# Largest entries of a weight across the partitions: a TensorE product with the identity in place of a GpSimd reduction

## The diff under test

TensorE multiplies the two columns of maxima, each broadcast along the free axis, with the identity: every partition of the result then holds the 128 maxima in a row. VectorE takes the maximum along the row. The GpSimd reductions are gone (25: 24 weights and the router). In the steps, the products stand ahead of the down tiles, the maxima and the scales stand after the sum `c21`, and in step 1 the last sums of ScalarE stand behind the copy of the up part.

```diff
-            def weight_reduced(m):
-                par, w = m // 3 % 2, m % 3
-                pool.wait_ge(w_am, 2 * m + 2)
-                nc.gpsimd.partition_all_reduce(am_all[:, par, w, :], am[:, par, w, :], P, ABSMAX).then_inc(w_am_all, 1)
...
+        def weights_of_step(s):
+            e, odd = s // 2, s % 2
+            if s == 1:
+                return [3]
+            return ([] if odd else [3 * e + 2]) + ([3 * (e + 1) + odd] if e + 1 < E else [])
...
+        def ps_largest(m):
+            if m < 3:
+                return bank[6][:, 0:2 * P]
+            return bank[7][:, 0:2 * P] if m % 3 == 2 else bank[7][:, 2 * P:4 * P]
...
@@ ScalarE, the steps
                     if s == 1:
+                        weight_scaled(3)
                         quarters_high(3)
                         sums_high(3)
                     weight_scaled(m)
                     quarters_high(m)
-                    sums_high(m)
+                    if s > 1:
+                        sums_high(m)
                 p1_copy(2 * s + 1)
+                if s == 1:
+                    sums_high(4)
...
@@ VectorE
-                largest = am_all[:, slot, w, 0:1]
-                nc.vector.scalar_tensor_tensor(largest, largest, TINY, am_all[:, slot, w, 1:2], ALU.max, ALU.max) \
-                    .then_inc(scaling, 1)
+                largest = am_all[:, slot, sl]
+                nc.vector.tensor_scalar(largest, largest, TINY, None, ALU.max).then_inc(scaling, 1)
...
+            def read_largest(m):
+
+                slot, w = (m // 3 % 2, m % 3) if m >= 0 else (ROUTER, 0)
+                both = m > 2 and m % 3 == 2 and m < 3 * E - 1
+                dve.wait_ge(am_mm, largest_turn(m) + (1 if both else 0))
+                nc.vector.tensor_reduce(am_all[:, slot, w:w + 1], ps_largest(m), AX.X, ALU.max).then_inc(am_read, 1)
...
+                if i == 1:
+                    read_largest(0)
+                if i == 4:
+                    read_largest(1)
...
             u2(0)
+            read_largest(2)
             weight_scale(2)
...
-                if e and not odd:
-                    weight_scale(3 * e + 2)
                 c22(n)
...
                 c21(n)
                 if s == 1:
                     route_mix()
-                elif e + 1 < E:
-                    weight_scale(m)
+                for other in weights_of_step(s):
+                    read_largest(other)
+                for other in weights_of_step(s):
+                    weight_scale(other)
                 coefficients(s - 1)
...
@@ TensorE
+            def largest(m):
+
+                slot, w = (m // 3 % 2, m % 3) if m >= 0 else (ROUTER, 0)
+                if m >= 0:
+                    pe.wait_ge(w_am, 2 * m + 2)
+                    pe.wait_ge(am_read, largest_turn(m) - (2 if m >= 6 and m % 3 == 0 else 1))
+                else:
+                    pe.wait_ge(wr_am, 2)
+                for n in range(2):
+                    last = nc.tensor.matmul(ps_largest(m)[:, n * P:(n + 1) * P],
+                                            am[:, slot, w, n:n + 1].broadcast_to([P, P]), ident[:], start=True, stop=True)
+                last.then_inc(am_mm, 1)
...
@@ TensorE, down(s, tiles)
+                for other in weights_of_step(s + 1) if tiles[0] == 0 and s + 1 < STEPS else []:
+                    if s:
+                        pe.wait_ge(combined, s * TPS)
+                    largest(other)
                 for d in tiles:
...
+                    if d == 1:
+                        for other in weights_of_step(s + 1)[-1:] if s + 1 < STEPS else []:
+                            pe.wait_ge(am_read, largest_turn(other))
+                    if s == 0 and d == 5:
+                        pe.wait_ge(combined, 4)
+                        largest(4)
+                        pe.wait_ge(am_read, largest_turn(4))
...
@@ TensorE, attention
                 if i == 0:
                     transpose_weights(1)
+                    largest(-1)
+                if i == 1:
+                    largest(0)
+                if i == 4:
+                    pe.wait_ge(tx_ready, 3)
+                    largest(1)
...
             p6(0)
+            pe.wait_ge(tx_ready, NB)
+            largest(2)
```

More of the change, by code:

```diff
@@ L12 @@
 AX = mybir.AxisListType
-ABSMAX = bass.bass_isa.ReduceOp.absmax
 P = 128
@@ L149, in build @@
         am = sb("am", [P, 3, 3, 2])
-        am_all = sb("am_all", [P, 3, 3, 2])
+        am_all = sb("am_all", [P, 3, 3])
         pow2 = sb("pow2", [P, 3, 3])
@@ L234, in build @@
         wr_am = sem("wr_am")
-        wr_am_all = sem("wr_am_all")
+        am_mm = sem("am_mm")
+        am_read = sem("am_read")
         wr_scaling = sem("wr_scaling")
@@ L246, in build @@
         w_am = sem("w_am")
-        w_am_all = sem("w_am_all")
         w_scaling = sem("w_scaling")
@@ L305, in gate_bufs, with largest_turn @@
             return order
+        def weights_of_step(s):
[3 more added lines that the diff above has]
+            return ([] if odd else [3 * e + 2]) + ([3 * (e + 1) + odd] if e + 1 < E else [])
         def quarter(of, i, j):
             return of[:, 2 * j:2 * j + 2, i * TB:(i + 1) * TB]
+        def largest_turn(m):
+            return m + 2
+        def ps_largest(m):
+            if m < 3:
+                return bank[6][:, 0:2 * P]
+            return bank[7][:, 0:2 * P] if m % 3 == 2 else bank[7][:, 2 * P:4 * P]
         QUARTERS = ((0, 0), (1, 1), (0, 1), (1, 0))
@@ L486, in _ @@
                 if i == 0:
-                    pool.wait_ge(wr_am, 2)
-                    nc.gpsimd.partition_all_reduce(am_all[:, ROUTER, 0, :], am[:, ROUTER, 0, :], P, ABSMAX) \
-                        .then_inc(wr_am_all, 1)
                     pool.wait_ge(gates_ready, 1)
@@ L493, in _ @@
                     residual(i)
-                if i == 1:
-                    weight_reduced(0)
                 if i == 2:
@@ L501, in _ @@
                 if i == 4:
-                    weight_reduced(1)
                     sums_low(0, (0, 1))
@@ L532, in _ @@
             hidden_deviation(NB - 2)
-            weight_reduced(2)
             token_sums_low(3, 1)
@@ L552, in _ @@
                 e, odd = s // 2, s % 2
-                if s == 1:
-                    weight_reduced(3)
                 if s:
@@ L557, in _ @@
                     hidden_low(s - 1, 3)
-                if e and not odd:
-                    weight_reduced(3 * e + 2)
                 if e + 1 < E and s:
@@ L565, in _ @@
                         second_sums(3)
-                        weight_reduced(4)
                         sums_low(3, range(4))
-                    else:
-                        weight_reduced(m)
                     first_sums(m)
@@ L835, in _ @@
                 hidden_high(s - 1, 3)
-                if s == 1:
-                    weight_scaled(3)
                 for k in range(4):
@@ L880, in router_weights_high @@
                                             apply_absolute_value=True).then_inc(wr_am, 1)
-                dve.wait_ge(wr_am_all, 1)
+                read_largest(-1)
+                dve.wait_ge(am_read, largest_turn(-1))
                 power_scale(ROUTER, 0, wr_scaling, 0, RTOP, 1.0 / XSCALE).then_inc(wr_scaled, 1)
@@ L900, in weight_scale @@
                 par = e % 2
-                dve.wait_ge(w_am_all, m + 1)
+                dve.wait_ge(am_read, largest_turn(m))
                 power_scale(par, w, w_scaling, m, TOP, 1.0 / XSCALE if w < 2 else 1.0).then_inc(w_scaled, 1)
@@ L1287, in _ @@
                 if s == 1:
-                    weight_scale(3)
                     route_top(M1)
@@ L1309, in _ @@
                         weight_max(4, (d,))
-                    if s == 1 and d == 3:
+                    if s == 1 and d == 4:
+                        read_largest(4)
                         weight_scale(4)
@@ L1403, in attended @@
                     pe.wait_ge(tx_ready, b)
+                if b == 0:
+                    pe.wait_ge(am_read, largest_turn(0))
+                if b == 3:
+                    pe.wait_ge(am_read, largest_turn(1))
                 for j in range(TT):
@@ L1458, in projected @@
                     if j == 0:
-                        pe.wait_ge(tx_ready, NB)
+                        pe.wait_ge(am_read, largest_turn(2))
                     else:
```

## The program it belongs to

```python
def reference(x, ctx, g_xattn, g_ffn, ...):
    x = x + tanh(g_xattn[0]) * xattn(layernorm(x), ctx, ...)      # 8 blocks
    y = layernorm(x)
    weights = golden_weights(y, Wr, temperature)                  # router: (tokens, 8 experts)
    gate = einsum('btd,edf->betf', y, Wg)                         # 8 x 512 x 512
    up = einsum('btd,edf->betf', y, Wu)
    h = silu(gate) * up
    e_out = einsum('betf,efd->betd', h, Wd)
    return x + tanh(g_ffn[0]) * einsum('bte,betd->btd', weights, e_out)
```

## Baseline

| | |
|---|---|
| time, median of 3 runs | 1179.07 us (1176.65 to 1180.06) |
| the profiled execution | 1180.68 us, span 1178.8 us |
| TensorE busy | 1083.2 us (92%) |
| VectorE busy | 677.7 us (57%) |
| GpSimd busy | 472.3 us (40%) |
| ScalarE busy | 393.7 us (33%) |
| TensorE busy, 0 to 230 us | 181.5 of 230 us |
| TensorE busy, 640 to 1060 us | 406.6 of 420 us |
| granted clock of TensorE, 230 to 326 us | 0.89 |
| granted clock of TensorE, from 326 us on | 1.00 |
| chain that ended last | PE 59%, DVE 23%, issue 10%, POOL 6%, ACT 2% |

### Profiler output for the unedited kernel

One profiled execution on the slowest core, in us unless ns is written; L12 is line 12 of the kernel. 1 busy time (PEld: TensorE's weight loads), 2 busy tenths in 40 slices (PEclk: granted clock), 3 DMA queues, 4 the chain that ended last, 5 costly groups with the idle time before them and its releaser, 6 DMA issues.

```text
span 1178.8 us, 12457 instructions
## 1 busy us (share of the span) xinstructions
PE 1083.2 (92%) x4936; PEld 503.5 (43%) x4936; DVE 677.7 (57%) x900; ACT 393.7 (33%) x490; POOL 472.3 (40%) x377
## 2 busy tenths in 40 slices
PE   5887887987799999999999999999999999999998
PEld 2454453433344443444444444444444444444443
DVE  2796997696273737373737373738373837373652
ACT  2364555542233413331333133313331333131310
POOL 1363674344626342634253425342534253421211
PEclk9898998998899999999999999999999999999999
DMA  4221200110201010100011101110011001000002
GB/s 128 105 72 36 72 19 1 37 36 0 72 1 41 32 36 1 39 33 36 1 29 44 36 1 30 43 36 1 29 44 36 1 25 47 1 1 1 1 35 107
DMA packets 22057, 39.61 MB, mean 34 GB/s; under 512 B 2672, under 2 KB 3312, under 8 KB 22000
## 3 DMA queue, kind: packets, MB, share of 16 engines
q1 hardware_dynamic: 20864, 38.29, 9.3%
q10 hardware_dynamic: 1136, 0.53, 0.2%
HBM read 34.62 MB, written 4.19 MB: 33 GB/s over the span
## 4 chain that ended last, share of the span: by engine, by line
PE 59%; DVE 23%; issue 10%; POOL 6%; ACT 2%; DMA 1%; DVEq 0%; SPq 0%; POOLq 0%; ACTq 0%
PE pair L1478 10%; PE pair L1482 10%; PE pair L1480 10%; PE pair L1538 9%; PE pair L1540 9%; PE pair L1539 9%; DVE ut L1214 8%; DVE ut L1154 5%; POOL hl L548 1%; DVE gt L1154 1%; DVE gt L1062 1%; PE pair L1376 1%; PE pair L1348 1%; PE pair L1364 1%; ACT hh L796 1%
## 5 line engine op out<-in xcount | busy, mean ns | idle before, releaser
L1478 PE MATMUL pair<-xoh,woh 128*128 128x512 f16 x896 | 342.2, 382 | 41.9 <-DVE ut L1154 18.8
L1480 PE MATMUL pair<-xol,woh 128*128 128x512 f16 x896 | 342.0, 382 | 0.0
L1482 PE MATMUL pair<-xoh,wol 128*128 128x512 f16 x896 | 341.8, 382 | 0.0
L1226 DVE SCALAR_TENSOR_TENSOR acc<-pair,coef,acc 128x512 f32<-128x512 f32 x128 | 95.9, 750 | 207.1 <-PE pair L1540 207.1
L1538 PE MATMUL pair<-wdh,hh 128*128 128x512 f16 x512 | 195.3, 381 | 6.4 <-DVE acc L1226 5.8
L1539 PE MATMUL pair<-wdl,hh 128*128 128x512 f16 x512 | 195.3, 381 | 0.0
L1540 PE MATMUL pair<-wdh,hl 128*128 128x512 f16 x512 | 195.1, 381 | 0.0
L1154 DVE SCALAR_TENSOR_TENSOR ut<-pair,up_coef,ut 128x1024 f32<-128x1024 f32 x80 | 102.3, 1279 | 114.4 <-PE pair L1482 99.9
L1478 PEld LDWEIGHTS pair<-xoh,woh 128*128 128x128 f16 x896 | 88.1, 98 | 157.9 <-DVE ut L1154 22.8
L548 POOL TENSOR_TENSOR hl<-ut,hh 128x1024 f16<-128x1024 f32 x48 | 103.1, 2150 | 113.9 <-ACT hh L796 107.0
L1482 PEld LDWEIGHTS pair<-xoh,wol 128*128 128x128 f16 x896 | 88.1, 98 | 107.3 <-issue 2.8
(11 more groups left out here) (162 smaller groups left out, 1132.0 us busy)
## 6 DMA issues: line engine op xcount, KB each, us to landing
raw<-in_L_ffn_Wg_dram SPq DMA_DIRECT2D x8, 1024.0 KB, 5.1
raw<-in_L_ffn_Wu_dram SPq DMA_DIRECT2D x8, 1024.0 KB, 5.3
raw<-in_L_ffn_Wd_dram SPq DMA_DIRECT2D x8, 1024.0 KB, 7.5
acc<-in_x_dram SPq DMA_DIRECT2D x8, 512.0 KB, 4.7
out_dram<-acc SPq DMA_DIRECT2D x16, 256.0 KB, 2.0
ut<-in_ctx_dram SPq DMA_DIRECT2D x7, 512.0 KB, 3.8
ut<-in_ctx_dram ACTq DMA_DIRECT2D x1, 512.0 KB, 3.9
wol<-in_L_xattn_ln_gamma_dram SPq DMA_DIRECT2D x1, 256.0 KB, 5.9
```

Source lines behind the costliest of these rows:

```text
L1226: nc.vector.scalar_tensor_tensor(a, ps_down[d % 2], coef[:, s % 2, d:d + 1], a, ALU.mult, ALU.add) \
L1478: nc.tensor.matmul(ps[:, t], a, xoh[:, q, left, k], start=(k == 0 and not more), stop=False, skip_group_check=True)
L1480: nc.tensor.matmul(ps[:, t], a, xol[:, q, left, k], start=False, stop=False, skip_group_check=True)
L1482: last = nc.tensor.matmul(ps[:, t], b, xoh[:, q, left, k], start=False, stop=(k == 1), skip_group_check=True)
```

## A guess before measuring

The prediction took TensorE to set the pace in the expert stage and a round of short waits between all engines in the attention stage. 35 us saved less 6 lost, about 30, gave 1149 us, range 1128 to 1166.

## On the chip

Change in run time: -3.1%.

The changed kernel takes 1144.12 us (1141.94 to 1145.19, 4 runs); the kernel before, timed again beside it, takes 1179.57 us. The ratio is 0.9688, with a 95% interval of 0.9668 to 0.9707: about 35 us less. The profiled execution has a span of 1142.6 us, against 1178.8 us.

A forecast was written before the change was run, and what follows sets the result against it.

The forecast's parts named there:

- The pause is 13 us, not the 0.37 us on record: GpSimd's queue: a reduction shows 0.37 us but stood still 5.97 us before and 7.15 us after, about 13 us in all.
- Two thirds of the pauses in the attention stage come back: Attention-stage pauses and step 1's 8 us, together about 45 us: two thirds, 30 us, return; another engine is nearly as late.
- TensorE's queue waits about 6 us for the maxima of weights 0 to 2: Attention stage: TensorE's queue waits in order for maxima of weights 0, 1 and 2, perhaps 2 us each, 6 us lost.
- In step 1 the copy of the up part stands behind sums that wait for GpSimd, and putting it ahead gives 8 us: Step 1: the copy at 313.24 stands behind sums waiting for GpSimd; putting it ahead was given 8 us.
- 5 us for a less tangled step: Step 1: 5 us saved for being less tangled, added to the 30 us from the pauses.
- The steps from step 2 on come out even: Expert steps: some 10 us of TensorE products, 0.5 us per weight, against an 11.3 us wait for a VectorE sum that goes.
- The strongest way to the other side: Product waits hold TensorE every step while VectorE reads banks, first-stage pauses hide equal waits: 1188 us; slower given 0.07.
- The sum: Whole kernel: 35 us saved, 6 us lost, about 30 us faster, predicted 1149 us.

## Afterwards

### Why the prediction was right, and where its terms were not

The prediction was 1149 us with a range of 1128 to 1166; measured were 1144.12 us. **The main cause is that GpSimd no longer stands still around its reductions.** With each reduction replaced by a plain GpSimd sum of the same two columns, at the same place and with nothing moved to TensorE (a kernel that leaves out the maximum across the partitions), the time was 1129.68 us against 1180.32 us: the pauses cost 50.6 us. The route over TensorE takes 13 to 14 us of that back: the changed kernel took 1144.12 us, and 1142.74 us in the runs beside the plain sums, with ScalarE's old order in step 1, which makes no difference there. About 35 us remain. Not all of the 50.6 us is waiting: TensorE's busy time fell from 1083.2 to 1068.4 us with the same products (4936 records in both), at a mean granted clock of 0.994 against 0.981. 1083.2 us times 0.981/0.994 is 1069 us, so by estimate these 15 us came back through the clock. The prediction had no term for it.

*The pause is 13 us, not the 0.37 us on record.* Right. A plain sum in the same place has no idle time around it: the residual of block 4 ended at 86.7 us, the sum began at 86.69 us and the low parts at 86.84 us. The profile names no releaser ("issue") for 24 of the 38 pauses; 13 behind a reduction it puts down to ScalarE, one ahead of a reduction to VectorE. But it shows what stands at their start. On GpSimd's own queue (POOLq) a pair of instructions `MODIFY_POOL_CONFIG` is on record ahead of each reduction, or of two in a row, and another behind it, and the standing still begins right behind each pair. First the records of two lines, then the chain near 106 us, then GpSimd's timeline in step 4:

```profile
L389 POOLq MODIFY_POOL_CONFIG  x36: 1/11/18, 36.6 to 1046.6; - x36
L426 POOLq MODIFY_POOL_CONFIG  x4: 82/83/83, 106.0 to 292.3; - x4
...
99.98 5.73 issue
105.71 0.37 POOL am_all L389
106.08 0.07 POOLq L426 x2
106.16 7.08 issue
...
461.39 0.72 POOL L389 PARTITION_ALL_REDUCE am_all<-am  x2 [6.01 <-issue]
```

One pair more stands where the kernel starts, at 1.3 us. It is the only one that is left after the change and with plain sums, at 1.1 us. First the changed kernel, then the one with plain sums, each at its `affine_select`:

```profile
L396 POOLq MODIFY_POOL_CONFIG  x2: 11/11/11, 1.1 to 1.1; - x2
```

```profile
L380 POOLq MODIFY_POOL_CONFIG  x2: 11/11/11, 1.1 to 1.1; - x2
```

Behind that first pair the next instruction starts within 0.1 us in all three kernels. Behind the pairs around the reductions it starts 5.4 to 7.8 us later in 31 of 38 cases, 11.2 us later in six and 30.3 us later in one; those seven are among the 13 that the view puts down to ScalarE. GpSimd's waits in the kernel before (waiter, releaser, total us, times, longest):

```profile
POOL t L397 <- ACT raw L606: 113.3, 12, 11.2
POOL am_all L389 <- issue: 100.8, 17, 7.0
POOL wdl L434 <- ACT wdh L644: 64.6, 7, 30.4
POOL wol L426 <- issue: 14.1, 2, 7.2
```

So the pauses go together with the pairs around the reductions; what a pair does, and what the engine does in the time behind it, is not on record. Reductions that follow each other, as at 461 us, have no pair between them: the 25 reductions had 19 pairs ahead and 19 behind.

*Two thirds of the pauses in the attention stage come back*, since behind each another engine is nearly as late. Right in size. On the chain that ended last, ahead of the first expert product, they were 12.3 us (router), 4.84 us (weight 0) and 13.2 us (weight 1), 30.3 us together; with plain sums the product came 20.9 us earlier. The theta products, the first of each block's scores, show it block by block. Their starts in the kernel before, blocks 1 and 6:

```profile
31.41 3.78 PE L1344 MATMUL pair<-ut,projT 128*128 128x512 f32 x4 [5.24 <-DMA ut<-in_ctx_dram]
...
138.50 1.88 PE L1344 MATMUL pair<-ut,projT 128*128 128x512 f32 x4
```

and with plain sums:

```profile
21.73 1.95 PE L1345 MATMUL pair<-ut,projT 128*128 128x512 f32 x4
...
117.43 1.88 PE L1345 MATMUL pair<-ut,projT 128*128 128x512 f32 x4
```

The lead is 9.7 us at block 1 (behind the router's pause) and 21.1 us at block 6 (behind those of weights 0 and 1, the second near 106 us). A fourth pause, from 191.65 to 198.22 us, ended behind the start of the first expert product (195.40 us) and gave only the 2.9 us that the next group of products had waited for it.

*TensorE's queue waits about 6 us for the maxima of weights 0 to 2.* Right: 3.8 us at weight 0, 2.2 us at weight 1, none at weight 2. The lead over the kernel before at the first expert product is 20.9 us with plain sums and 13.7 us after the change: the route, its waits and its products together, takes 7.2 us.

*In step 1 the copy of the up part stands behind sums that wait for GpSimd, and putting it ahead gives 8 us.* Here a step failed, in its cause and its size. The order alone, in the kernel before, gave 9.1 us (1171.21 us), but the changed kernel with the old order took 1142.74 us, no longer than with the new one. The sums that ScalarE did first were late because GpSimd had paused; without the pause they are done in time. And steps 0 and 1 together gave 18.1 us, where the forecast's sum had about 10: two thirds of the 8 us, and 5 us for a less tangled step. Of the 18.1 us, 12.5 are waiting: the 7.4 us for the copy, the 2.9 us for the second group of products, and part of a 5.0 us wait for the first combined tile. Two things were missing from the sum.

First, GpSimd beside VectorE: the pauses around the reduction of weight 3 held up GpSimd's subtractions for the hidden part, which then ran beside a later part of VectorE's routing. One of VectorE's routing instructions in the kernel before, while GpSimd stood still, then beside its subtractions, and the subtractions:

```profile
261.03 0.29 DVE L1122 TENSOR_TENSOR wol<-wol,woh 128x128 f32<-128x128 f32 x1
...
265.38 2.13 DVE L1122 TENSOR_TENSOR wol<-wol,woh 128x128 f32<-128x128 f32 x1
...
265.24 4.26 POOL L548 TENSOR_TENSOR hl<-ut,hh 128x1024 f16<-128x1024 f32 x2 [6.83 <-issue]
```

The same instruction took 0.29 and 2.13 us. After the change GpSimd has finished its subtractions by 239.7 us and this instruction takes 0.29 us both times (one earlier in the routing takes 1.98 us beside them), and TensorE's wait of 5.0 us for the first combined tile gives way to one of 2.3 us for the reading of a product. How much of that is due to the pause is not shown apart: with plain sums the subtractions, held up only by the 3.42 us that the sum waited for VectorE's maxima, still ran beside the routing, and the wait was 2.6 us:

```profile
230.75 2.10 DVE L1116 TENSOR_TENSOR wol<-wol 128x128 f32<-128x128 f32 x1
...
230.48 4.35 POOL L549 TENSOR_TENSOR hl<-ut,hh 128x1024 f16<-128x1024 f32 x2
```

Second, the waits of 5.0 and 7.4 us were followed by a low granted clock (0.70 from 280 to 290 us, 0.58 from 310 to 322 us), and TensorE was busy for 5.6 us more in steps 0 and 1 than after the change. The kernel before around the end of the 7.4 us, in a window:

```profile
310.00:322.00 12.00, 7.69 (x23) 2.91 (x24) 3.85 (x3) 4.06 (x5) 6.85 (x6) 0.58 0.25 87
```

The clock of 0.58 stands behind a stretch, from about 307 to 314 us, in which TensorE was idle. Behind the wait, until about 320 us, its products started every 0.43 us and took 0.63 us on record, ahead of it they started every 0.22 us and took 0.38 us:

```profile
306.12 0.38 PE L1478 MATMUL pair<-xoh,woh 128*128 128x512 f16 x1
306.34 0.38 PE L1480 MATMUL pair<-xol,woh 128*128 128x512 f16 x1
...
315.56 0.63 PE L1478 MATMUL pair<-xoh,woh 128*128 128x512 f16 x1
315.99 0.63 PE L1480 MATMUL pair<-xol,woh 128*128 128x512 f16 x1
```

After the change every slice of 10 us from 260 to 290 us has 1.00; the slice before, from 250 to 260 us, has 0.83 in both kernels (behind a wait of 3.3 us before the change, of 2.3 us after it).

*The steps from step 2 on come out even: 10 us of products against a wait of 11.3 us for a VectorE sum that stood behind a scale waiting for GpSimd.* The wait went as forecast; none for that sum is left there. The products were sized too high. The busy time of TensorE in these steps rose by 7.0 us for some 19 weights, 0.37 us each where I had 0.5. So these steps gave 4.1 us.

*The strongest way to the other side: TensorE is held in every step until VectorE has read the products out of their bank.* These readings hold it in steps 0 and 1 alone, 3.1 us together. Behind 290 us TensorE has no wait for them: the products stand ahead of the first down tile and VectorE reads them while TensorE works on that tile (products at 314.48 us, the tile from 315.37 us, the two readings from 315.82 us, 0.74 us).

*The sum.* That it came within 5 us is in part luck. By stage the forecast held about 19 us for the attention stage (two thirds of 36.9 us of pauses, less 6), 10 us for steps 0 and 1 and nothing for the steps behind; measured were 14.0, 18.1 and 4.1 us, so some 5 us too much in one stage set off part of 12 us too little in the others.

### What to carry to other kernels

Read the idle time on both sides of an instruction before pricing it by its own duration: an instruction of 0.37 us cost 13 us of its queue, and 35 of 1179 us came back by moving its work to an engine that was 92% busy. Here TensorE products with the identity and a VectorE maximum took the largest of two columns across the partitions in about 0.4 us on each of the two engines (0.37 us of TensorE's busy time, 0.42 us for the `tensor_reduce` of 128x256). Two cures of one wait do not add: undo each from the final kernel too, since the new order of ScalarE in step 1 was worth 9.1 us before and nothing after.

### What was not expected of the hardware

VectorE's `tensor_tensor` of 128x128 took 0.29 us with GpSimd idle and 2.13 us with GpSimd working on a `tensor_tensor` of its own, seven times as long and about as long as that one (4.26 us for two); so here it mattered to VectorE too where a pause put GpSimd's work. Of the instructions with one input some were longer beside GpSimd and some not: with plain sums a `tensor_reduce` of 128x128 kept its 0.29 us, a `tensor_scalar` of 128x16 took 1.66 us against 0.17 us in the kernel before. A plain `tensor_tensor` of 128x2 on GpSimd took 0.19 us with no idle time around it in block 4, while the reduction in the same place stood in some 13 us of idle time, with a pair of `MODIFY_POOL_CONFIG` at the start of both halves; of two reductions in a row the second followed the first with no idle time and no pair between them (0.72 us for both at 461.39 us). And two waits of TensorE, of 5.0 and 7.4 us, were each followed by a stretch at a lower granted clock (0.70 from 280 to 290 us, 0.58 from 310 to 322 us), and removing the one of 7.4 us alone, by the order of ScalarE, gave 9.1 us.
